# Linear-attention language-model block on one core: two layernorms share one power on GpSimd, the low-rank product moves inside kv's projection, the first gathers are spread

## What was changed

One variance addition, one power and one pair of columns now serve the first norm of tile `u + 1` and the second norm of tile `u - 4`; `xn2` is written after `xn`. On POOL, the base gather comes behind that power, the state addition waits for `xn_ready`, and the power of the per-head norm takes a sum over 33 columns, the last of which is the clipped denominator times eps times 32 (the factor left out goes into `O_TO_F16`). The low-rank product stands between kv's matmuls with the high part of the normed tile and those with its low part. The gathers of iteration -1 are divided between iterations -1 and 0.

```diff
                 eng.wait_ge(s, min(GT * g + c + 1, TILES) * per)
+        def norms_due(g, u):
+            return slice(0 if due(g, u + 1) else 1, 2 if due(g, u - 4) else 1)
+        def norms_wait(eng, s, g, u):
+            eng.wait_ge(s, g * GT + (u + 2))
+        def meanvar_of(c, which):
+            return meanvar[:, (c + which) % 2, which]
         def slot_wait(eng, s, g, c, per):
...
-                    tile_wait(pool, vareps_ready, g, c)
+                norms = norms_due(g, u)
+                if norms.start < norms.stop:
+                    norms_wait(pool, vareps_ready, g, u)
                     if fetch:
                         tile_wait(pool, slot_ready, g, u + GT)
-                    pool.tensor_tensor(rstd[:, c % 2, 0:1], vareps[:, c % 2, 0:1], minus_half[:, 0:1],
-                                       ALU.pow).then_inc(rstd_ready, 1)
+                    pool.tensor_tensor(rstd[:, (u + 1) % 2, norms], vareps[:, (u + 1) % 2, norms],
+                                       minus_half[:, norms], ALU.pow).then_inc(rstd_ready, 1)
+                if fixed(g) and GT * g + u == 0:
+                    gather_lora((2, 3))
+                    gather(3)
+                if fetch:
+                    gather(u)
+                next_rows = u == 1 and due(g, 0) and due(g, 2 * GT)
                 c = u - 2
                 if due(g, c):
                     tile_wait(pool, state_kept, g, c)
+                    tile_wait(pool, xn_ready, g, u + 1)
                     pool.tensor_tensor(state[:, c % B], state[:, c % B], state_new[:, c % 2], ALU.add
                                        ).then_inc(state_ready, 1)
-                    tile_wait(pool, meansq_ready, g, c)
-                    pool.tensor_tensor(onorm[:, c % 2], meansq[:, c % 2], minus_half[:], ALU.pow
-                                       ).then_inc(onorm_ready, 1)
-                next_rows = u == 1 and due(g, 0) and due(g, 2 * GT)
                 if next_rows:
                     lora_slots(g + 2)
-                c = u - 3
-                if due(g, c):
-                    tile_wait(pool, vareps2_ready, g, c)
+                if due(g, c):
+                    tile_wait(pool, sumsq_ready, g, c)
                     if next_rows:
                         pool.wait_ge(lora_slots_ready, g + 3)
-                    pool.tensor_tensor(rstd[:, c % 2, 1:2], vareps[:, c % 2, 1:2], minus_half[:, 0:1],
-                                       ALU.pow).then_inc(rstd2_ready, 1)
+                    pool.tensor_tensor(onorm[:, c % 2], sumsq[:, c % 2], minus_half[:], ALU.pow
+                                       ).then_inc(onorm_ready, 1)
                 if fixed(g) and GT * g + u == -1:
                     gather(2)
-                    gather(3)
                     lora_slots(1)
                     pool.wait_ge(lora_slots_ready, 2)
-                    gather_lora(range(GT))
+                    gather_lora((0, 1))
                 if u > 0 and due(g, 0) and due(g, 2 * GT):
                     if fixed(g) and g == 0 and u == 1:
                         pool.wait_ge(lora_slots_ready, 3)
                     gather_lora([u - 1])
                 elif u == 0 and due(g, -GT) and due(g, GT):
                     gather_lora([3])
-                if fetch:
-                    gather(u)
             run_pipeline(pool, iteration)
...
-            def norm_stats(g, c, which, sums, first, second):
+            def norm_stats(g, c, which, sums, done):
                 hold_on_constant(dve)
                 tile_wait(dve, sums, g, c)
-                dve.bn_aggr(meanvar[:, c % 2, which], stats6[:, which]).then_inc(first, 1)
-                tile_wait(dve, first, g, c)
-                dve.tensor_scalar(vareps[:, c % 2, which:which + 1], meanvar[:, c % 2, which, 1:2], NORM_EPS,
-                                  None, ALU.add).then_inc(second, 1)
-            def normed(g, c, which, dst, ready, done):
-                tile_wait(dve, ready, g, c)
+                dve.bn_aggr(meanvar_of(c, which), stats6[:, which]).then_inc(done, 1)
+            def norm_variances(g, u):
+                norms = norms_due(g, u)
+                if norms.start < norms.stop:
+                    if norms.start == 0:
+                        tile_wait(dve, meanvar_done, g, u + 1)
+                    if norms.stop == 2:
+                        tile_wait(dve, meanvar2_done, g, u - 4)
+                    dve.tensor_scalar(vareps[:, (u + 1) % 2, norms], meanvar[:, (u + 1) % 2, norms, 1], NORM_EPS,
+                                      None, ALU.add).then_inc(vareps_ready, 1)
+            def normed(g, u, which, dst, done):
+                c = u - 4 if which else u + 1
+                norms_wait(dve, rstd_ready, g, u)
                 dve.tensor_scalar(dst[:, c % 2:c % 2 + 1], h_all[:, at(g * GT + c, 1), :],
-                                  meanvar[:, c % 2, which, 0:1], rstd[:, c % 2, which:which + 1],
+                                  meanvar_of(c, which)[:, 0:1], rstd[:, (u + 1) % 2, which:which + 1],
                                   ALU.subtract, ALU.mult).then_inc(done, 1)
...
-                if due(g, c):
-                    normed(g, c, 1, xn2, rstd2_ready, xn2_ready)
                 c = u + 1
                 if due(g, c):
-                    norm_stats(g, c, 0, stats_done, meanvar_done, vareps_ready)
+                    norm_stats(g, c, 0, stats_done, meanvar_done)
+                norm_variances(g, u)
                 if i == -1:
...
-                    normed(g, c, 0, xn, rstd_ready, xn_ready)
+                    normed(g, u, 0, xn, xn_ready)
+                if due(g, u - 4):
+                    normed(g, u, 1, xn2, xn2_ready)
                 if i == -1:
                     low_attn_weights((0, 3))
...
-                    dve.tensor_scalar(denom2[:].unsqueeze(2), squares[:, c % 2, :, DH:DV], 1.0, NORM_EPS,
-                                      ALU.max, ALU.mult).then_inc(denom2_done, 1)
-                    dve.tensor_reduce(ssq[:], squares[:, c % 2, :, 0:DH], AX.X, ALU.add).then_inc(ssq_done, 1)
-                    tile_wait(dve, ssq_done, g, c)
-                    tile_wait(dve, denom2_done, g, c)
-                    dve.scalar_tensor_tensor(out=meansq[:, c % 2], in0=ssq[:], scalar=1.0 / DH, in1=denom2[:],
-                                             op0=ALU.mult, op1=ALU.add).then_inc(meansq_ready, 1)
+                    one_more = squares[:, c % 2, :, DH:DV]
+                    dve.tensor_scalar(one_more, one_more, 1.0, NORM_EPS * DH, ALU.max, ALU.mult
+                                      ).then_inc(squares_clipped, 1)
+                    tile_wait(dve, squares_clipped, g, c)
+                    dve.tensor_reduce(sumsq[:, c % 2], squares[:, c % 2], AX.X, ALU.add).then_inc(sumsq_ready, 1)
                 c = u + 1
                 if due(g, c):
...
             def iteration(g, u):
                 i = GT * g + u if fixed(g) else None
+                def free_turn_bank():
+                    tile_wait(pe, xn_lo_ready, g, u)
+                    if fixed(g):
+                        tile_wait(pe, xn2_t_ready, g, u - 5)
+                        tile_wait(pe, lora_t_ready, g, u + 1)
+                        tile_wait(pe, o_lo_ready, g, u - 4)
+                def lora_term():
+                    c = u + 1
+                    if due(g, c):
+                        free_turn_bank()
+                        if fixed(g):
+                            tile_wait(pe, h_ready, g, u)
+                        pe.matmul(lora_out, lora_t[0:96, c % 2], lora_b_stack[0:96, :], start=True, stop=True
+                                  ).then_inc(lora_done, 1)
...
                     tile_wait(pe, xn_lo_ready, g, c)
+                    lora_term()
                     for k in range(KD):
                         last = pe.matmul(kv_bank, x_t[:, 1, k], wkv_t[:, 0, k], start=False,
                                          stop=(k == KD - 1))
...
+                else:
+                    lora_term()
...
...
```

More of the change, by code:

```diff
@@ L66, in lm_tower @@
     HALF = GF // 2
+    O_TO_F16 = NORMED_TO_F16 * DH**0.5
     OT = D // P
@@ L119, in lm_tower @@
         rstd = sb("rstd", [P, 2, 2])
-        ssq = sb("ssq", [P, H])
-        denom2 = sb("denom2", [P, H])
-        meansq = sb("meansq", [P, 2, H])
+        sumsq = sb("sumsq", [P, 2, H])
         onorm = sb("onorm", [P, 2, H])
@@ L290, in lm_tower @@
         squares_ready = sem("squares_ready")
-        ssq_done = sem("ssq_done")
-        denom2_done = sem("denom2_done")
-        meansq_ready = sem("meansq_ready")
+        squares_clipped = sem("squares_clipped")
+        sumsq_ready = sem("sumsq_ready")
         onorm_ready = sem("onorm_ready")
@@ L305, in lm_tower @@
         meanvar2_done = sem("meanvar2_done")
-        vareps2_ready = sem("vareps2_ready")
-        rstd2_ready = sem("rstd2_ready")
         xn2_ready = sem("xn2_ready")
@@ L600, in iteration @@
```

(40 more changed lines are left out.)

## The computation

```python
h = base_weight[x] + einsum('bsr,rd->bsd', lora_A[x], lora_B) * 2.0        # (2, 2048, 256), rank 8
n = layernorm(h)
q, k, v = (einsum('bsd,ed->bse', n, W) for W in (Wq, Wk, Wv))              # 8 heads of 32
o = chunked_linear_attn(q, k, v)                                           # state carried along s
o = o / maximum(abs(sum(q * cumsum(k), -1)), 1.0)
o = o * rsqrt(mean(o * o, -1) + 1e-5) * norm_w                             # per head
h = h + einsum('bse,de->bsd', o, Wo)
x = act_qdq(layernorm(h))
up, gate = act_qdq(x @ qdq(w_up).T), act_qdq(x @ qdq(w_gate).T)
h = h + act_qdq(act_qdq(gate * qdq(sigmoid(gate))) * up) @ qdq(w_down).T
```

## Baseline

| | before |
|---|---|
| median of 3 runs | 616.49 us (607.77 to 617.31) |
| profiled execution | 607.71 us, span 606.0 us |
| PE busy | 547.4 us (90%) |
| DVE busy | 446.1 us (74%) |
| ACT busy | 346.6 us (57%) |
| POOL busy | 222.9 us (37%) |
| chain that ended last | PE 39%, POOL 22%, issue 20%, DVE 15%, ACT 3% |
| waits, 62 to 262 us: POOL `onorm` for DVE `meansq` | 48.2 us in 24 |
| same stretch: PE's load at L1497 for DVE's low part | 15.9 us in 23 |
| same stretch: DVE `normed` for POOL `rstd` | 10.2 us in 21 |

### Profiler output for the unedited kernel

How to read it: one execution, slowest core, us unless ns; L and a number is a source line. 1 busy time by engine, 2 the same in 40 slices (tenths; PEclk the granted TensorE clock), 3 DMA queues, 4 the chain that set the end, 5 groups by cost and what they waited for, 6 DMA issues and landing times.

```text
span 606.0 us, 11781 instructions
## 1 busy us (share of the span) xinstructions
PE 547.4 (90%) x3943; PEld 353.9 (58%) x3943; DVE 446.1 (74%) x908; ACT 346.6 (57%) x586; POOL 222.9 (37%) x286
## 2 busy tenths in 40 slices
PE   3588789999999999999878999998998999979997
PEld 2255567767777767777753444443333444448886
DVE  6556888888888888888763555579999899945542
ACT  1332345444454545455444555599997777769870
POOL 6523557766667666554420000034554000000000
PEclk8667999999999999999999999999999999999999
DMA  3500001111111011110000000000000000022533
GB/s 96 182 11 11 28 27 37 30 34 35 27 35 35 27 35 36 28 36 19 18 28 2 0 0 0 0 0 1 1 0 1 0 1 0 0 69 76 168 125 119
DMA packets 18993, 20.86 MB, mean 34 GB/s; under 512 B 2704, under 2 KB 17680, under 8 KB 18960
## 3 DMA queue, kind: packets, MB, share of 16 engines
q1 hardware_dynamic: 16160, 16.01, 8.1%
q0 software_dynamic: 2560, 4.33, 2.9%
q10 hardware_dynamic: 240, 0.10, 0.1%
HBM read 12.04 MB, written 8.39 MB: 34 GB/s over the span
## 4 chain that ended last, share of the span: by engine, by line
PE 39%; POOL 22%; issue 20%; DVE 15%; ACT 3%; POOLq 0%; DVEq 0%; DMA 0%; ACTq 0%
POOL onorm L620 5%; POOL big L580 4%; PE scores_ps L1688 3%; PE scores_ps L1693 3%; PE side_ps L1688 3%; PE side_ps L1693 3%; PE scores_ps L1689 3%; PE side_ps L1689 3%; POOL big L666 3%; POOL rstd L608 2%; DVE big L1205 2%; PE side_ps L1620 2%; POOL big L567 2%; PE side_ps L1777 2%; PE side_ps L1776 2%
## 5 line engine op out<-in xcount | busy, mean ns | idle before, releaser
L672 ACT ACTIVATE big<-side_ps 32x66 f32<-32x66 f32 (+4 forms) x265 | 81.7, 320 | 90.1 <-PE side_ps L1572 31.5
L672 ACT ACTIVATE quant<-big,scales 128x1536 int16<-128x1536 f32 (+3 forms) x52 | 75.6, 1464 | 13.2 <-DVE scales L955 13.2
L620 POOL TENSOR_TENSOR onorm<-meansq,minus_half 128x8 f32<-128x8 f32 x32 | 53.0, 1656 | 61.2 <-DVE meansq L1240 61.2
L672 ACT ACTIVATE big<-side_ps,scales 128x256 f32<-128x256 f32 x96 | 38.8, 472 | 61.1 <-PE side_ps L1497 59.8
L1620 PE MATMUL side_ps<-big 128*128 128x33 f32 x512 | 59.8, 272 | 0.0
L1620 PEld LDWEIGHTS side_ps<-big 128*128 128x128 f32 x512 | 59.7, 192 | 0.0
L1320 DVE TENSOR_REDUCE absmax<-big 128x1 f32<-128x1536 f32 (+1 forms) x32 | 55.9, 1749 | 2.5 <-DVE big L1380 1.6
L1147 DVE TENSOR_SCALAR big<-big,meanvar,rstd 128x256 f32<-128x256 f32 (+1 forms) x64 | 35.4, 553 | 12.7 <-POOL rstd L608 11.5
L1205 DVE TENSOR_TENSOR big<-scores_ps,xregion 128x512 f32<-128x512 f32 x64 | 43.4, 680 | 0.0
L1688 PE MATMUL scores_ps<-xregion,up_hi 128*128 (+1 forms) x96 | 36.5, 380 | 3.6 <-DVE up_absmax L1327 2.3
L1688 PE MATMUL side_ps<-xregion,up_hi 128*128 (+1 forms) x96 | 36.5, 380 | 2.8 <-DVE up_absmax L1327 2.8
(11 more groups left out here) (191 smaller groups left out, 1396.6 us busy)
## 6 DMA issues: line engine op xcount, KB each, us to landing
h_kept<-big SPq DMA_DIRECT2D x32, 128.0 KB, 1.7
xregion<-h_kept SPq DMA_DIRECT2D x8, 512.0 KB, 4.4
out_h<-xregion SPq DMA_DIRECT2D x16, 256.0 KB, 2.3
xregion<-in_L_ffn_w_up SPq DMA_DIRECT2D x1, 768.0 KB, 4.9
xregion<-in_L_ffn_w_gate SPq DMA_DIRECT2D x1, 768.0 KB, 6.7
xregion<-in_L_ffn_w_down SPq DMA_DIRECT2D x1, 768.0 KB, 8.6
big<-in_L_tok_lora_A,lora_slot POOLq DMA_INDIRECT x32, 2.4
big<-in_L_tok_base_weight,idx_slot POOLq DMA_INDIRECT x32, 2.7
```

The costliest lines, as they stand in the source:

```text
L620: pool.tensor_tensor(onorm[:, c % 2], meansq[:, c % 2], minus_half[:], ALU.pow).then_inc(onorm_ready, 1)
L672: return act.activation(dst, src, ACT.Copy, scale=scale)
```

## Measured

Run time went down by 4.4%.

The changed kernel takes 581.0 us, median of 4 runs (580.07 to 581.12), against 612.1 us, median of 4 (606.94 to 617.31), for the kernel before. The ratio is 0.956, 95% interval 0.954 to 0.959, so it is 4.4% faster. Two of the four runs of the kernel before, 616.49 and 617.31 us, were slow ones, and the ratio leaves them out: it compares 581.0 us with about 607.4 us. The profiled execution took 581.03 us, span 578.9 us, against a span of 606.0 us.

The account below looks back on a forecast made before the run. POOL and DVE's per-tile ring was taken to bound the loop, with TensorE next. Loop 16 us, ramp about 6 and 3, tail 2: 27 us off 616.5 gives 589 us, range 573 to 602.

Parts of the forecast that it names:

- POOL and DVE's ring sets the loop: Attention loop: no engine is full; POOL and DVE hand work round once per tile, 8.13 us between two powers.
- The ring loses the second power and the base gather and falls to 6.6 us: Attention loop: POOL and DVE's cycle per tile falls from 8.13 to about 6.6 us, less than TensorE allows.
- its largest term, 1.25 us: POOL in the loop: base gather, 0.95 us and 0.30 before it, moves to where POOL waited for DVE anyway.
- the 0.4 us that were counted: DVE in the loop: the second `normed` step moves into the cycle with POOL and adds about 0.4 us.
- TensorE's own work, 7.4 us per tile, is the next limit: Attention loop: TensorE, 38.64 us busy in 40, has an estimated 7.4 us of work per tile.
- The low-rank product's place counts only in the ramp, about 6 us: Ramp: product moves ahead of kv's low part, on the chain to the next norm; about 6 us over five or six tiles.
- Three gathers fewer before the second tile's power, 3 us: Ramp: three gathers fewer ahead of the second tile's power save about 3 us.
- A later `xn2` could hold up the transposes: Strongest counter-case: TensorE is full, later `xn2` delays its transposes 0.4 us per tile, time ends near 612 us.
- The sum of 27 us: Whole kernel: gains in looped tiles, ramp and tail together take 27 us off 616.5.
- 9 us for the ramp: Ramp: about 6 us from the low-rank product's earlier place and about 3 us from fewer gathers.
- 16 us for 24 looped tiles: Attention loop: 0.65 us saved for each of 24 looped tiles, 16 us.
- The forecast pace, 7.7 us: Attention loop: 7.7 us per tile, TensorE's 7.4 us with small waits, against an average near 8.35.

Follow-up runs that it names:

- the thin output projection: Changed kernel with the two low-part products, four of six output-projection matmuls per tile, left out: 580.4 us, ratio 0.957 to the kernel before.

## Looking back

### Why the prediction was right in its time and its direction, and where its steps failed

**The main cause.** The kernel became 4.4% faster and takes 581.0 us (589 us was forecast, 573 to 602) because two rings of engines that lay close together were shortened at once. The first ring is POOL and DVE: per-head power, gathers, power for the layernorms, norm steps on DVE, sum of squares, next per-head power. The second runs from DVE's low part of the normed tile through TensorE's low-rank product, and its kv, q and scores, back to DVE. A looped tile takes as long as the longer one. Before, it took 8.32 us by the first ring. With everything changed but the low-rank product left in its old place it took 7.84 us, by the second ring, as its waits are read, and the whole kernel 600.4 us. With only the product moved it took 8.36 us, still by the first ring, and the kernel 601.2 us against 607.6. With both it takes 7.48 us. By spans, the product alone gives 8.5 us (606.0 - 597.5), the rest alone 10.7 us (606.0 - 595.3), both together 27.1 us: 7.9 us exist only when both are done. By the medians of the runs, against 607.6 us, it is 6.4, 7.2 and 26.6 us, and 13.0 us exist only with both.

**"POOL and DVE's ring sets the loop": right.** The product's move alone left the loop's pace where it was. With the base gather put back and the shared power split in two, 0.36 us more of POOL made a tile 0.38 us longer than with the gather alone put back.

**"The ring loses the second power and the base gather and falls to 6.6 us": the pieces were mis-weighed.** The gather was its largest term, 1.25 us, and bought 0.10 us per tile: with the gather alone put back a tile took 7.58 us instead of 7.48, and the kernel 583.5 us, not to be told from 581.0. Two things ate up the term. From the end of the per-head power to the start of the norms' power the timelines show 2.76 us with the gather in between and 1.97 us without: 0.79 us, as POOL then waits 0.53 us for DVE's variances. And the gather's new place puts POOL's state addition beside DVE's weight pieces, which costs DVE 0.31 us per tile in the stretch that now binds. That the tile would be faster by as much without this collision was not tried. What brought the ring down from 8.32 to 7.58 us was the rest. One power of two columns took 0.72 us where 0.73 was estimated, and the second power, 0.54 us and 0.20 us in front of it, was gone; splitting the shared power gave back 0.38 of these 0.74 us. The other 0.36 us were not taken apart; letting the state addition wait for the normed tile took 0.18 us off the kernel before by itself. The second norm step did not lengthen DVE's part by the 0.4 us that were counted, since the two steps now take 0.73 us together, where the one in the ring took 0.83 us alone.

**"TensorE's own work, 7.4 us per tile, is the next limit": the number was near, the reason wrong.** A tile takes 7.48 us. But with four of the six output-projection matmuls left out, about 0.43 us of TensorE per tile, it still took 7.48 us and the kernel 580.4 us; TensorE waited 0.5 us per tile for a copy of ScalarE in their place. TensorE showed 39.4 us busy in 40 in the changed kernel and yet its work was not what bound it. The Trainium skill's page "Perfetto Trace Analysis", section "Identifying the Most-Contended Engine", says that the busy share of matmuls is not a good measure of how close a kernel is to its roofline. No run here measures a distance to a roofline; what this trace shows is that a busy share of 99% did not tell what sets a tile's time either. The limit is the second ring; the timelines of the changed kernel show one turn of it, DVE's low part, TensorE, ScalarE and DVE again:

```profile
132.38 0.41 DVE L1165 SCALAR_TENSOR_TENSOR big<-side_ps,big 128x256 f16<-128x256 f32 x1
...
136.38 0.42 DVE L1165 SCALAR_TENSOR_TENSOR big<-side_ps,big 128x256 f16<-128x256 f32 x1 [0.28 <-ACT big L675]
...
139.90 0.41 DVE L1165 SCALAR_TENSOR_TENSOR big<-side_ps,big 128x256 f16<-128x256 f32 x1
```

```profile
131.97 0.38 PE L1522 MATMUL side_ps<-xregion,big 128*128 128x512 f16 x1
132.19 0.38 PE L1523 MATMUL side_ps<-xregion,big 128*128 128x512 f16 x1
132.94 0.27 PE L1507 MATMUL side_ps<-xregion,big 96*128 96x256 bf16 x1 [0.37 <-DVE big L1165]
...
134.24 0.73 PE L1567 MATMUL scores_ps<-big 32*128 32x128 f32 x16
134.90 0.44 PE L1585 MATMUL side_ps<-ident,big 128*128 128x128 f32 x2
...
135.36 0.41 PE L1608 MATMUL side_ps<-ident,big 128*128 128x128 f32 x2
```

```profile
135.37 0.98 ACT L675 ACTIVATE big<-side_ps 128x256 f32<-128x256 f32 x3 [0.49 <-PE side_ps L1585]
```

The low part at 132.38 lets TensorE go on at 132.94; its turned blocks reach ScalarE at 135.37; DVE waits for them until 136.38, and then works through its list to the next low part at 139.90, 7.52 us after the last. At each hand-over the receiving engine waits, 0.37, 0.49 and 0.28 us, so the ring has no slack in this tile. TensorE is close behind. In the four tiles that begin at 132.94, 140.46, 147.69 and 155.14, the low-rank product comes 0.75, 0.48, 0.26 and 0.26 us behind the matmul before it, while kv's matmuls follow each other at 0.22 us. That leaves 0.22 us per tile in the mean, so an estimate of TensorE's own work from these rows is 7.26 us. The experiment shows that less work on TensorE does not shorten a tile; that this ring is the limit is read from the trace and was not tried by shortening it.

**"The low-rank product's place counts only in the ramp, about 6 us": wrong, and the largest miss.** Putting it back alone cost 19.4 us (600.4 against 581.0). By the profiles, whose spans lie 16.4 us apart, 6.3 us are lost before the first per-head power, 3.3 between the 1st and the 8th, 4.4 between the 8th and the 20th, in the loop, and 2.4 behind. In the kernel before DVE waited for the product too, 0.34 us in one tile, but that cost nothing as long as the first ring was longer. Once that was shortened, the wait, 0.23 us in the tile that was read, lay on the longest ring: a tile took 7.84 us instead of 7.48.

**"Three gathers fewer before the second tile's power, 3 us": mis-sized.** With the first gathers together again the first per-head power came 1.4 us later (44.50 against 43.12 us).

**"A later `xn2` could hold up the transposes": this did not happen.** Between 100 and 200 us TensorE's weight loads for turning a normed tile waited for DVE's norm step 12 times before, 5.1 us in all, and the trace of the changed kernel has no such wait there.

**The sum of 27 us: near in its total, and luck had a part in it.** The spans lie 27.1 us apart. The forecast had 9 us for the ramp, 16 us for 24 looped tiles and 2 us for the tail. Measured are 12.7 us up to the 8th per-head power, 14.9 us for the 24 tiles from there to the 32nd, and a loss of 0.5 us behind it. The hardware loop has only 16 iterations; in it a tile gained 0.84 us and not 0.65, and in the unrolled tiles behind it less. The forecast pace, 7.7 us, was TensorE's 7.4 us with some waiting and not the ring's 6.6, so the wrong weight of the gather did not enter the time. That the second ring, which the prediction did not name, ends so near to that pace, at 7.48 us, is luck.

### What to carry to other kernels

When two rings are nearly as long as each other, here 8.32 and 7.84 us per tile, a change to either alone shows little and a change to both shows more than the sum (8.5 and 10.7 us alone, 27.1 us together, by the spans): look for the second-longest ring before pricing the shortest step out of the first. A busy share near 100% on TensorE is not a limit until taking work away from it makes the kernel faster. Undo the parts of a change one at a time: the part with the largest row here, a gather of 1.25 us, was the one that could be put back almost for nothing, 0.10 us per tile.

### What was not expected of the hardware

A POOL addition of 128x264 elements slows some DVE steps that read and write SBUF when they overlap, and what a wait between the two gains depends on the step that the addition meets next. The norm step of 128x256 elements took 0.83 us beside the addition and about 0.41 us without; once POOL waited for it, the weight piece behind it went from 346 to 599 ns, or from 544 to 793 ns, and the tile gained 0.18 us of the 0.42. In the changed kernel with the base gather put back, the addition fell beside the masking step, and neither the norm steps (0.41 us) nor the weight pieces (352 and 550 ns) lost anything. The masking step, which reads its scores from PSUM, took 0.68 us in every kernel. The addition itself took 0.73 us beside the norm step, 0.76 us beside the weight pieces and 0.79 us beside the masking step, so it lost little where DVE lost most. The Trainium skill's page "SBUF — State Buffer", section "Who interferes with whom", says that DVE and GpSimd share a pair of SBUF ports, that a copy or `tensor_scalar` in a two-port mode contends for it, and that a DVE instruction with two SBUF inputs contends with a GpSimd instruction that reads SBUF. The trace agrees in kind, with the numbers just given: the steps that lost are a copy, `tensor_scalar`s and a `tensor_tensor` with two SBUF inputs, and the masking step has one input in PSUM. That the first two ran in a two-port mode, no run here shows.

TensorE's mean granted clock in the ramp, as a share of full speed, differs between the kernels: 0.61, 0.69 and 0.77 in the three stretches of 15 us from 15 to 60 us before, and 1.00, 0.85 and 0.93 after. It is not what won the 6.8 us before the first per-head power. With the product in its old place the clock was 0.96 from 15 to 30 us and 0.70 from 30 to 45 us, and the power came at 49.42 us. With only the gather put back it was 0.67 and 0.89, and the power came at 42.19 us; with the thin output projection it was 0.77 and 0.77, and the power came at 43.28 us.
